# Maxima matmuls of two heads in two row tiles of 64 rows

### What does this kernel compute?

```python
q = jnp.transpose(qkv[:, :, 0], (0, 2, 1, 3))
k = jnp.transpose(qkv[:, :, 1], (0, 2, 1, 3))
v = jnp.transpose(qkv[:, :, 2], (0, 2, 1, 3))
scores = jnp.einsum('bhqe,bhke->bhqk', q, k) * scale
attn = jax.nn.softmax(scores, axis=-1)
out = jnp.einsum('bhqk,bhke->bhqe', attn, v)
```

### What does the change do?

The first pass uses 64 contraction rows in place of 72 (the product of the two smallest parts is left out), in its own tensors `q1` and `k1`, which hold head `pr` in partitions 0 to 63 and head `pr + 2` in partitions 64 to 127. A pair of matmuls is now two heads at one key chunk, each in its own row tile, where it was one head at two key chunks; the reduction writes two maxima where it wrote one. The loads of these tensors change (one transfer covers up to 24 partitions, queries through a broadcast), and `q` of the first chunk is loaded last before the stage. In the loop over key tiles both slots of pairs now stand behind the second score matmul.

```diff
--- before.py
+++ after.py
@@ -32,6 +32,9 @@
 PARTS = 3
 ROWS = PARTS * PARTS * HD
 ROWS_M = ROWS + PARTS * GH
+ROWS_1 = [(0, 0, PARTS), (PARTS * HD, 1, PARTS), (2 * PARTS * HD, 2, PARTS - 1)]
+TILE_1 = 64
+PR = GH // 2
 VC = HD + 1
 LEAD = 8
 HOLE = 1
@@ -952,7 +955,8 @@
 
 
     q = m.sb("q", [ROWS_M, CHUNKS, GH, CHUNK], BF16, stack=kv_stack)
-    k1 = m.sb("k1", [ROWS, GH, T], BF16, stack=kv_stack)
+    q1 = m.sb("q1", [P, CHUNKS, PR, CHUNK], BF16, stack=kv_stack)
+    k1 = m.sb("k1", [P, PR, T], BF16, stack=kv_stack)
 
     neg_part = m.sb("neg_part", [P, TPC, 32], BF16, stack=kv_stack)
     zeros = m.sb("zeros", [P, CHUNK], BF16, stack=kv_stack)
@@ -1061,18 +1065,25 @@
             def load_keys(half):
 
                 t = slice(half * (T // 2), (half + 1) * (T // 2))
-                for i in range(PARTS):
-                    for j in range(PARTS):
-                        r = (i * PARTS + j) * HD
-                        sp.dma_start(k1[r:r + HD, :, t], key_rows[j, :, 0:GH, t]).then_inc(preloaded, 16)
+                for pr in range(PR):
+                    for side in range(2):
+                        for at, i, n in ROWS_1:
+                            r = side * TILE_1 + at
+                            sp.dma_start(k1[r:r + n * HD, pr, t], key_rows[0:n, :, side * PR + pr, t])\
+                                .then_inc(preloaded, 16)
+
+            def load_queries():
+                for pr in range(PR):
+                    for side in range(2):
+                        for at, i, n in ROWS_1:
+                            r = side * TILE_1 + at
+                            rows = query_rows[i, :, side * PR + pr, 0:CHUNK].unsqueeze(0).to_broadcast([n, HD, CHUNK])
+                            sp.dma_start(q1[r:r + n * HD, 0, pr, :], rows).then_inc(preloaded, 16)
 
             write(0)
             write(1)
             written(0)
-            for i in range(PARTS):
-                for j in range(PARTS):
-                    r = (i * PARTS + j) * HD
-                    sp.dma_start(q[r:r + HD, 0, :, :], query_rows[i, :, 0:GH, 0:CHUNK]).then_inc(preloaded, 16)
+            load_queries()
             write(2)
             write(3)
             written(1)
@@ -1085,9 +1096,13 @@
             written(4)
             load_keys(1)
             write(7)
+            for i in range(PARTS):
+                for j in range(PARTS):
+                    r = (i * PARTS + j) * HD
+                    sp.dma_start(q[r:r + HD, 0, :, :], query_rows[i, :, 0:GH, 0:CHUNK]).then_inc(preloaded, 16)
             for i in range(PART_RING):
                 sp.wait_ge(parts_out[i], 16 * len(jobs) // PART_RING)
-            sp.wait_ge(preloaded, 16 * PARTS * PARTS * (1 + 2))
+            sp.wait_ge(preloaded, 16 * (PARTS * PARTS + 3 * 2 * PR * PARTS))
 
 
     m.stage()
@@ -1095,7 +1110,7 @@
     STEPS = TILES * GH
     PAIRS = STEPS // 2
     q_loaded = [m.sem(f"q_loaded{i}") for i in range(CHUNKS)]
-    k1_loaded = [m.sem(f"k1_loaded{i}") for i in range(GH)]
+    k1_loaded = [m.sem(f"k1_loaded{i}") for i in range(PR)]
     k2_loaded = [m.sem(f"k2_loaded{i}") for i in range(2)]
     v_loaded = [m.sem(f"v_loaded{i}") for i in range(2)]
     s1_ready, s1_used = m.sem("s1_ready"), m.sem("s1_used")
@@ -1111,7 +1126,7 @@
 
         ex = [m.xT[:, :].rearrange("p (h t) -> p h t", t=CHUNK),
               m.xn[:, :, :].rearrange("p (h a) d -> p h (a d)", a=TPC)]
-        mx = m.sb("mx", [P, GH, TPC, CHUNKS // 2], stack=stack)
+        mx = m.sb("mx", [P, GH, TPC, CHUNKS], stack=stack)
         neg = m.sb("neg", [P, GH, TPC], stack=stack)
         neg_rest = m.sb("neg_rest", [P, 2, GH, TPC], stack=stack)
 
@@ -1132,8 +1147,9 @@
 
 
         DMAS_M = 16 * (P // 32)
-        DMAS_Q = 16 * PARTS * PARTS
+        DMAS_Q = 16 * (PARTS * PARTS + 2 * PR * PARTS)
         DMAS_K = 16 * PARTS * PARTS
+        DMAS_K1 = 16 * 2 * PARTS
 
         def load_q(eng, g, qc):
             for i in range(PARTS):
@@ -1141,13 +1157,20 @@
                     r = (i * PARTS + j) * HD
                     eng.dma_start(q[r:r + HD, qc, :, :],
                                   query_rows[i, :, bass.ts(g, GH), qc * CHUNK:(qc + 1) * CHUNK]).then_inc(q_loaded[qc], 16)
-
-        def load_k1(eng, g, h):
-            for i in range(PARTS):
-                for j in range(PARTS):
-                    r = (i * PARTS + j) * HD
-                    eng.dma_start(k1[r:r + HD, h, :], key_rows[j, :, bass.ts(g * GH + h, 1), :])\
-                        .then_inc(k1_loaded[h], 16)
+            for pr in range(PR):
+                for side in range(2):
+                    for at, i, n in ROWS_1:
+                        r = side * TILE_1 + at
+                        rows = query_rows[i, :, g * GH + side * PR + pr, qc * CHUNK:(qc + 1) * CHUNK].unsqueeze(0)\
+                            .to_broadcast([n, HD, CHUNK])
+                        eng.dma_start(q1[r:r + n * HD, qc, pr, :], rows).then_inc(q_loaded[qc], 16)
+
+        def load_k1(eng, g, pr):
+            for side in range(2):
+                for at, i, n in ROWS_1:
+                    r = side * TILE_1 + at
+                    eng.dma_start(k1[r:r + n * HD, pr, :], key_rows[0:n, :, g * GH + side * PR + pr, :])\
+                        .then_inc(k1_loaded[pr], 16)
 
         def load_k2(eng, g, half):
             t = slice(half * (T // 2), (half + 1) * (T // 2))
@@ -1184,12 +1207,12 @@
                 u = g * CHUNKS + qc
                 load_next_q(g, qc, last)
                 if qc == CHUNKS - 2 and not last:
-                    for h in range(GH):
-                        if h == GH - 1:
+                    for pr in range(PR):
+                        if pr == PR - 1:
                             load_maxima(u + 1, CHUNKS - 1)
 
-                        sp.wait_ge(s1_ready, (u + 1) * PAIRS + (h + 1) * PAIRS // GH)
-                        load_k1(sp, g + 1, h)
+                        sp.wait_ge(s1_ready, (u + 1) * PAIRS + (pr + 1) * PAIRS // PR)
+                        load_k1(sp, g + 1, pr)
                 elif qc == CHUNKS - 1 and not last:
                     for half in range(2):
                         if half == 1:
@@ -1258,17 +1281,18 @@
             def first_pass(u, i):
 
                 g, qc = u // CHUNKS, u % CHUNKS
-                h, qt = 2 * i // (TPC * CHUNKS), 2 * i // CHUNKS % TPC
+                pr, qt, kc = i // (TPC * CHUNKS), i // CHUNKS % TPC, i % CHUNKS
                 if i == 0 and u > 0:
                     pe.wait_ge(q_loaded[qc], DMAS_Q * (g + 1 if qc > 0 else g))
-                if qc == 0 and g > 0 and 2 * i % (TPC * CHUNKS) == 0:
-                    pe.wait_ge(k1_loaded[h], DMAS_K * g)
+                if qc == 0 and g > 0 and i % (TPC * CHUNKS) == 0:
+                    pe.wait_ge(k1_loaded[pr], DMAS_K1 * g)
                 if u > 0 or i >= 2:
                     pe.wait_ge(s1_used, u * PAIRS + i - 1)
-                queries = q[0:ROWS, qc, h, :].rearrange("r (p t) -> r t p", t=TPC)[:, qt, :]
-                for kc in (2 * i % CHUNKS, 2 * i % CHUNKS + 1):
-                    mm = nc.tensor.matmul(m.ps[:, S1B[2 * (i % 2) + kc % 2], :], queries,
-                                          k1[:, h, kc * CHUNK:(kc + 1) * CHUNK], start=True, stop=True)
+                for side in range(2):
+                    rows = slice(side * TILE_1, (side + 1) * TILE_1)
+                    queries = q1[rows, qc, pr, :].rearrange("r (p t) -> r t p", t=TPC)[:, qt, :]
+                    mm = nc.tensor.matmul(m.ps[:, S1B[2 * (i % 2) + side], :], queries,
+                                          k1[rows, pr, kc * CHUNK:(kc + 1) * CHUNK], start=True, stop=True)
                 mm.then_inc(s1_ready, 1)
 
             def ahead(u, slot):
@@ -1323,11 +1347,11 @@
                 for kt in range(TILES):
                     n = u * STEPS + kt * GH
                     score(n + 3)
+                    score(n + 4)
                     ahead(u, 2 * kt)
-                    score(n + 4)
+                    ahead(u, 2 * kt + 1)
                     score(n + 5)
                     score(n + 6)
-                    ahead(u, 2 * kt + 1)
                     weigh(u, kt)
             for n in range(LAST + 3, LAST + GH + 3):
                 score(n)
@@ -1365,8 +1389,9 @@
             def maxima(u, first=False):
                 for i in range(PAIRS):
                     dve.wait_ge(s1_ready, u * PAIRS + (i + 1))
-                    h, qt, kc = 2 * i // (TPC * CHUNKS), 2 * i // CHUNKS % TPC, i % (CHUNKS // 2)
-                    nc.vector.reduce_max(mx[:, h, qt, kc:kc + 1], m.ps[:, 2 * (i % 2):2 * (i % 2) + 2, :], AX.XY)\
+                    pr, qt, kc = i // (TPC * CHUNKS), i // CHUNKS % TPC, i % CHUNKS
+                    both = mx[:, :, qt, kc].rearrange("p (s r) -> p r s", r=PR)[:, pr, :]
+                    nc.vector.reduce_max(both, m.ps[:, 2 * (i % 2):2 * (i % 2) + 2, :], AX.X)\
                         .then_inc(s1_used, 1)
```

(1 more changed line is left out.)

### What did one profiled run look like?

How to read it: one execution, slowest core, us unless ns; L and a number is a source line. 1 busy time by engine, 2 the same in 40 slices (tenths; PEclk the granted TensorE clock), 3 DMA queues, 4 the chain that set the end, 5 groups by cost and what they waited for, 6 DMA issues and landing times. The chain is left out here.

```text
span 1830.9 us, 21847 instructions
## 1 busy us (share of the span) xinstructions
PE 1625.1 (89%) x7408; PEld 700.5 (38%) x7408; DVE 1327.2 (72%) x1954; ACT 860.9 (47%) x1502; POOL 222.6 (12%) x145
## 2 busy tenths in 40 slices
PE   6987589999999999999998898899995566589999
PEld 3433212222222222222222433366663242366665
DVE  5775678888888888888880677666655899746554
ACT  2533416777777777777778343322222100132221
POOL 2222210000000000000000123211101244201110
PEclk8998659999999999999999898899996677799999
DMA  6000420011000100111000000000000000000000
GB/s 172 3 0 1 111 43 2 8 31 28 25 9 28 31 24 8 28 31 24 2 2 2 1 0 0 0 1 1 0 1 0 1 1 0 1 1 6 6 6 6
DMA packets 32017, 29.44 MB, mean 16 GB/s; under 512 B 7788, under 2 KB 27032, under 8 KB 31928
## 3 DMA queue, kind: packets, MB, share of 16 engines
q1 hardware_dynamic: 31928, 28.31, 6.3%
HBM read 22.13 MB, written 4.19 MB: 14 GB/s over the span
## 5 line engine op out<-in xcount | busy, mean ns | idle before, releaser
L1369 DVE TENSOR_REDUCE mx<-ps 128x1 f32<-128x1024 f32 x512 | 602.7, 1219 | 118.7 <-PE ps L1270 117.4
L1270 PE MATMUL ps<-k,q 72*128 72x512 bf16 x1024 | 321.5, 397 | 27.2 <-PEq L968 17.8
L1357 ACT ACTIVATE xT<-ps 128x512 f32<-128x512 f32 x512 | 277.7, 597 | 123.5 <-PE ps L1298 117.3
L1357 ACT ACTIVATE xn<-ps 128x512 f32<-128x512 f32 x512 | 278.0, 600 | 84.8 <-PE ps L1298 79.9
L1298 PE MATMUL ps<-q,k 84*128 84x512 bf16 x1024 | 309.3, 383 | 6.1 <-ACT xT L1357 4.4
L1298 PEld LDWEIGHTS ps<-q,k 84*128 84x128 bf16 x1024 | 96.2, 97 | 364.9 <-ACT xn L1357 144.8
L855 ACT ACTIVATE silu<-ps 128x512 f32<-128x512 f32 x144 | 85.3, 596 | 265.2 <-PE ps L828 261.9
L890 DVE TENSOR_TENSOR hid<-ps,silu 128x512 f32<-128x512 f32 x144 | 97.8, 689 | 90.8 <-PE ps L832 89.1
L828 PE MATMUL ps<-xT,ew 128*128 (+1 forms) x288 | 151.0, 606 | 6.5 <-PEq L1800 4.8
L1270 PEld LDWEIGHTS ps<-k,q 72*128 72x128 bf16 x1024 | 112.7, 115 | 112.8 <-DVE mx L1369 46.6
L818 PEld LDWEIGHTS ps<-ew,hid 128*128 128x128 f32 x1152 | 138.7, 192 | 30.6 <-issue 29.9
(11 more groups left out here) (246 smaller groups left out, 1680.9 us busy)
## 6 DMA issues: line engine op xcount, KB each, us to landing
k<-k_parts SPq DMA_DIRECT2D x90, 64.0 KB
q<-q_parts SPq DMA_DIRECT2D x144, 32.0 KB
k<-k_parts SPq DMA_DIRECT2D x108, 32.0 KB
ew<-in_L_ffn_w_dram SPq DMA_DIRECT2D x2, 1024.0 KB
wraw<-in_L_ffn_w_dram SPq DMA_DIRECT2D x3, 512.0 KB, 6.7
q_parts<-part SPq DMA_DIRECT2D x4, 384.0 KB, 6.0
k_parts<-part SPq DMA_DIRECT2D x4, 384.0 KB, 2.7
v<-values SPq DMA_DIRECT2D x8, 144.0 KB, 6.3
```

The lines of the kernel that those rows point to most:

```text
L1270: mm = nc.tensor.matmul(m.ps[:, S1B[2 * (i % 2) + kc % 2], :], queries, k1[:, h, kc * CHUNK:(kc + 1) * CHUNK], start=True, stop=True)
L1357: nc.scalar.activation(ex[kt % P_RING][:, h, :], m.ps[:, BANK[n], :], ACT.Exp)\
L1369: nc.vector.reduce_max(mx[:, h, qt, kc:kc + 1], m.ps[:, 2 * (i % 2):2 * (i % 2) + 2, :], AX.XY)\
```

### How fast was the old version?

| | |
|---|---|
| median of 3 runs | 1832.38 us (1824.74 to 1832.76) |
| profiled execution, own time | 1832.68 us |
| its span | 1830.9 us |
| TensorE (PE) busy | 1625.1 us (89%) |
| VectorE (DVE) busy | 1327.2 us (72%) |
| ScalarE (ACT) busy | 860.9 us (47%) |
| maxima, VectorE, 512 reductions | 602.7 us busy, 1219 ns each, 118.7 us idle before them |
| maxima, TensorE, 1024 matmuls | 321.5 us busy, 397 ns each |

### What did the forecast say?

TensorE was taken as the limit of the key tile, with VectorE's 2.36 us and one restart close below. 1832 - 43 (full units) + 4 (loads) = 1793; predicted 1792 us, range 1756 to 1824.

### Did it help?

The edit saved 1.1% of the run time.

The changed kernel takes 1810.03 us (median of 4 runs, 1806.73 to 1810.47) against 1831.54 us (4 runs): a ratio of 0.9886, 95% interval 0.9859 to 0.9913. It is faster by some 21 us, about half of the 40 that were forecast. Against those medians the gain would be some 15 us.

A forecast was written before the change was run, and what follows sets the result against it.

The forecast's parts named there:

- The key tile: In the loop over key tiles: one key tile falls from 2.81 us to 2.62, 0.19 saved.
- The price of a change of the array's shape: On TensorE in each key tile: two more changes of the tile shape, about 0.10 us each.
- the second pair's wait for its buffer: In a key tile with both pairs together: the second waits a little for its buffer; no separate size given.
- its 0.55 for a staggered weight load: On TensorE per key tile: two pairs side by side cost 0.43 us, perhaps 0.55 with a staggered weight load.
- The units: In the 14 full units: 0.19 us saved in each of 16 key tiles, 43 us in all.
- The loads before the stage: Before the first maxima: 18 more transfers at 0.34 us of issue, costing some 4 us.
- The first unit: In the first unit, with extra pairs: held by VectorE, so no gain counted.
- The other side: In 240 key tiles: row tiles do not overlap, shape changes add 48 us, about 1884 us; slower given 0.11.

The follow-up runs named there:

- those medians: The kernel before, unchanged, run again beside the follow-up experiments: 1824.3 to 1826.5 us (medians of 10 to 13 runs).

### Why the forecast held, and where its sizes were off

The main cause is shown: two heads' matmuls run side by side in two row tiles. In the loop over key tiles TensorE is the limit, and two pairs of maxima matmuls now take it 0.46 us in place of 0.86; with both heads put into the same row tile, all else equal, they took 0.41 us more and the kernel 1928 us. The order alone, on the kernel before, changed nothing to the better (1832 us, 1.0035 of the kernel before as it ran beside it).

- **The key tile** was forecast at 2.62 us, from 2.81. It takes 2.625 (before 2.815). The price of a change of the array's shape was forecast at 0.10 us, two more of them per key tile. It comes out as 0.11 by two comparisons: five changes against four took 2.73 and 2.625 us (row tiles with the pairs apart and together), four against two with equal matmuls 3.03 and 2.81 (both heads in one row tile, and the full array). In both comparisons the place or the tile of the pairs differs too; no run changes the shape alone. The Trainium skill, page "TensorEngine Tiling (Array Packing)", section "Tiling Modes", says that changing the tiling mode drains the engine. The trace agrees as far as a change seems to cost 0.11 us; what happens in it is not shown.
- **Why 2.62**: the forecast took 2.5 to 2.6 us for TensorE and the rest for the second pair's wait for its buffer. Its own terms add up to 2.81 - 0.86 + 0.43 + 0.20 = 2.58, and to 2.70 with its 0.55 for a staggered weight load; with the measured 0.46 and 0.22 they give 2.63. The wait is next to nothing: with VectorE's reductions halved the key tile still takes 2.60, so TensorE's own matmuls and changes of shape fill it. That 2.62 was met so closely is partly luck.
- **The units**: the step that failed is "0.19 saved ... 16 key tiles in each of 14 full units: 43 us". Measured: 33 us, 2.37 a unit in place of 3.04. It counted all key tiles as ordinary. In each unit one has three pairs and the next VectorE's seven short operations. With the pairs standing together the third pair waits 1.08 us for VectorE to free a buffer, and a unit's excess over its 16 key tiles grew from 1.05 to 1.72 us. With the pairs apart (one behind the first score matmul, one behind the fourth) in three key tiles around that place and in the first unit, and the loads before the stage in their old form, the third pair waits 0.23 us and the kernel takes 1778.7 us.
- **The loads before the stage**: forecast "18 more transfers at 0.34 us of issue, some 4 us". Measured: a start 14.7 us later (219.6 to 234.3). The count was right and the price was not: a transfer of the new form, of 24 or 16 partitions, takes 0.71 us in the queue, not the 0.34 of the old form of 8. Three sets of 12 at 8.5 to 8.7 us stand where three sets of 9 took 3.0 to 3.2. With 48 transfers of the old form for the first pass in place of 36 of the new one the start came at 222.9 us, and the kernel took 1795 us.
- **The first unit** carries the 32 pairs of the next one in 12 key tiles in place of 16, and was forecast as no gain, being held by VectorE. This stretch went from 53.7 to 54.2 us, so the number held, with 1.8 gained in the first pass ahead of it. But VectorE's work is not what holds it: with the row tiles and the pairs apart it takes 46.8 us with the same reductions. The order cost about what the tiles gave there: in traces where the clock does not fall there, the stretch takes 51.6 us with the pairs together and 46.9 with them apart. The granted clock has a share in it as well, at 0.50 for 10.2 us of the stretch before and for 6.8 us after.
- **The other side** (tiles that do not overlap, 1884 us) did not happen; forced, with both heads in one tile, the kernel took 1928 us, of which the late start, waits and a fallen clock are a part.

In sum 33 and 2 us gained, 15 lost at the start: 19.6 us by the two traces, 21.5 by the medians, some 15 against the later medians of the kernel before; the forecast was 40.

### What carries over to other kernels?

Two matmuls of 64 contraction rows in two row tiles cost an engine that is full little more than one (four in 0.46 us, in place of 0.86); put them together, since each change of the array's shape seems to have had a price (0.11 us here). Then look at the places where the work is not even: an order that suits the ordinary step can make a wait where three pieces fall into one step, and another order for those few steps gave back 15 us here (1794 to 1779 us; 12.6 by the two traces, 4.8 of it in the first unit). Before a slower time is put down to the edit, read the granted clock of each unit: moving the third pair behind the weighing left the unit at 43.7 us, and the kernel lost 5 us while the clock fell in six units of fourteen. Price a transfer by its own form, not by the form next to it.

### What was not expected of the hardware?

- Fewer, larger transfers were dearer to issue: 0.71 us on average in sets of 24 and 16 partitions (keys from three and two parts, 48 and 32 KB; queries by a broadcast, 24 and 16 KB), 0.34 us for 8 partitions (32 KB, and also with 64 KB). Whether the number of DMA engines sets it was not tried by itself.
- With both heads in one tile, behind a stand of 0.89 us, TensorE's granted clock fell from 1.00 to 0.50 for 6.8 us in six of 14 units, some 3 us each. With the third pair behind the weighing it fell behind a stand of 1.40 us, for 3.4 us, in six of 14 units as well, some 1.5 us each. In the other units the same stands were followed by no fall, and in the changed kernel's loop, with a stand of 1.08 us in each unit, the clock stayed at 1.00. What decides it stays open.
- At the start of the first unit's second pass the clock fell in some traces and not in others, with the same code there: the stretch took 46.9 us without and 49.1 with a fall of 6.8 us.
